# Keys straight from SBUF into the score operands, a second key buffer, and a different order of one batch, in a gated cross-attention and expert kernel

## The chip, the cores and the metric

One core of one Trainium2 chip. Times are device microseconds of one launch of the whole kernel; the span is the part that the hardware profiler covers, from the first to the last instruction. TensorE (PE; its weight loads are PEld), VectorE (DVE), ScalarE (ACT), GpSimd (POOL) and SyncE (SP, which issues nearly all DMAs here) run in parallel and meet at semaphores.

## The reference

Sixteen batches of 112 rows of 256 numbers attend to 375 context rows each, with 16 heads of 16 dims. Then each row goes through a shared expert and through one of eight routed experts.

```python
x = x + tanh(g_xattn[0]) * xattn(_layernorm(x), ctx, ctx, Wq, Wk, Wv, Wo, bo)   # x (16,112,256), ctx (16,375,256)
#   q, k, v = x @ Wq.T, ctx @ Wk.T, ctx @ Wv.T   in 16 heads of 16
#   softmax(q k^T / 4) v, then @ Wo.T + bo
x = x + tanh(g_ffn[0]) * ffn(_layernorm(x), ...)
#   normed = layernorm * ln_w + ln_b; top-1 of 8 experts by normed @ router_w
#   hidden + silu(xe @ gate) * (xe @ up) @ down  of the chosen expert  + the same of a shared expert
```

## The kernel before

Three stages follow one another: a first stretch (weights turned, the layer norm and the query projections of all batches, the keys of the first batches; to about 58 us), the attention (one batch after another, to about 312 us), and the experts (from there to the end). The change is in the attention and in what feeds it in the first stretch.

**Scores.** Queries and keys are each split into three bf16 parts whose sum is the float32 value. A score is the sum of the six products of parts that matter, so one matmul with a contraction of 6 x 16 = 96 rows gives it: `qst` and `kst` ("stacks") hold for each head six blocks of 16 dims, the part of each block by `Q_PARTS` and `K_PARTS`. Two more rows of `kst` are ones, and two of `qst` take the negated row maximum in two bf16 parts, so that the exponential needs no subtraction. There are two stacks of each, for even and odd batches (`p`).

**How the keys get there.** `project_k` makes the keys of one half (eight heads, `o` or `hh`) in PSUM with 128 partitions (16 dims x 8 heads). `first_part` (ScalarE), `rest` (VectorE), `second_part` (ScalarE) and `third_part` (GpSimd) write the three parts into `kp`. SP's `store_keys` writes them to DRAM (`k_parts_dram`), and `load_keys` reads them back in three DMAs of 3, 2 and 1 parts, rows of 6,000 B, into `kst`, once the stores have landed (`k_out`) and the stack is free (`sc_done`, in `load_stack`). Queries take the same way; their store writes all six blocks, and one DMA per half loads a batch, in pieces of 224 B.

**One batch on TensorE** (`batch(b, p)`), in its written order; `sc hh c` is a block of scores of eight heads against one chunk of 128 keys (line L623), `max` a matmul of one head of the next batch for its maximum (L600), which VectorE reduces (L1314):

```
sc 0 0 | max 0,1 | turn_max(b, 1) | values(b-1, 1) | max 2,3 | project_k(b+2, 0)
sc 0 1 | max 4,5 | project_k(b+2, 1)
sc 0 2 | max 6,7 | project_v(b+1), two chunks
sc 1 0 | max 8,9 | turn_max(b+1, 0) | project_v(b+1), third chunk
sc 1 1 | max 10,11 | output(b-1) | max 12,13 | turn_ctx(b+3), first half
sc 1 2 | max 14,15 | turn_ctx(b+3), second half | values(b, 0)
```

Two PSUM banks take the maxima in turn, so a `max` matmul waits for the reduction two heads before it (`red`). `turn_max` (L610) transposes the split maxima `mparts`, which `split_max` makes from eight reductions. `output` (L649) shares its bank with `turn_max`; VectorE's `add_attention` follows it. `scores` waits for the exponential of the block before (`exp_ok`).

**VectorE's order** in a batch: maxima 0, 1; `turn_out(b-1)`; maxima 2, 3; rest of the keys, half 0; maxima 4, 5; `turn_back`; rest of the keys, half 1; maxima 6, 7; `split_max`; maxima 8, 9; `put_values`; maxima 10, 11; `add_attention(b-1)`; maxima 12 to 15; `split_max`; rest of the context of `b+3` (L1222); statistics (L1255). The middle ten batches run in hardware loops of two batches each.

**SP's order** in a batch: both key stores of `b+2`; for each half the wait for the stack, one query load and three key loads; the context of `b+4`; and in turn the weights of an expert (`eu`, `ed`, 512 KB each) or cleared rows for the expert stage.

Functions that the diff touches, and their callers:

## Time and profile before

| | |
|---|---|
| median of 3 runs | 534.2 us (532.03 to 537.34) |
| the profiled execution | 532.84 us, its span 531.1 us |
| mean granted TensorE clock in it | 0.982 |
| PE busy | 475.1 us (89%), 4548 matmuls |
| DVE busy | 386.5 us (73%) |
| ACT busy | 267.2 us (50%) |
| POOL busy | 165.1 us (31%) |
| DMA | 75.42 MB, mean 142 GB/s |

Busy times are shares of the whole span over three stages with different limits. Matmuls are pipelined and their ends are modelled, so a busy PE is not PE at its peak. Idle time of an engine that nobody waits for costs nothing.

### The profile page before, as it was taken

The page shows a single profiled execution, that of the slowest core. Times are in us where ns is not written, and L with a number is a line of the kernel's source. Part 1 is how long each engine was busy: PE and PEld are TensorE (multiplying, and loading weights), DVE is VectorE, ACT ScalarE, POOL GpSimd, SP SyncE. Part 2 cuts the span into 40 slices and gives each one's busy share as a digit, 9 for nine tenths or more (in the row PEclk, how much of TensorE's full clock was granted, in tenths as well). Part 3 has the DMA queues.
Part 4 walks back from the last instruction along what each step waited for, and adds up shares of the span by engine and source line. Part 5 has one row for each costly group of instructions (what it writes and reads, how often), then busy time and mean ns, then how long its engine had stood idle before and what let it go on. Part 6 is the DMA issues. An engine that isn't in the chain of part 4 may idle for free.

```text
span 531.1 us, 13410 instructions
## 1 busy us (share of the span) xinstructions
PE 475.1 (89%) x4548; PEld 385.8 (73%) x4549; DVE 386.5 (73%) x859; ACT 267.2 (50%) x409; POOL 165.1 (31%) x169
## 2 busy tenths in 40 slices
PE   4677589999999999999999888799999999999992
PEld 3454468877788778777788666678887788888882
DVE  4895577887878778777879978976633777777761
ACT  2441566655666556655666365112113566666650
POOL 6432112220122102211124534542065245454542
PEclk9999699999999999999999999989999999999998
DMA  8989776598676976878866960081133221222200
GB/s 205 216 203 213 244 151 167 137 237 186 149 212 170 220 176 147 206 173 197 200 166 156 243 217 1 1 316 36 35 104 100 68 77 53 72 68 66 72 20 0
DMA packets 79459, 75.42 MB, mean 142 GB/s; under 512 B 31083, under 2 KB 70336, under 8 KB 79426
## 3 DMA queue, kind: packets, MB, share of 16 engines
q1 hardware_dynamic: 76642, 69.46, 52.4%
q0 software_dynamic: 2784, 5.52, 3.3%
q8 instruction: 20, 0.33, 0.3%
q14 instruction: 13, 0.11, 0.1%
HBM read 52.53 MB, written 23.91 MB: 144 GB/s over the span
## 4 chain that ended last, share of the span: by engine, by line
PE 44%; DVE 16%; DMA 14%; issue 8%; SPq 7%; POOL 7%; ACT 2%; DVEq 0%; POOLq 0%; ACTq 0%
DMA kst<-k_parts_dram 9%; PE single L893 7%; PE single L862 6%; PE single L874 6%; DVE negmax L1314 5%; PE single L641 4%; PE pair L490 3%; PE single L600 3%; POOL sorted_rows_dram L1824 3%; POOL kp L1732 3%; PE single L649 3%; DMA k_parts_dram<-kp 3%; SPq L366 2%; PE single L519 2%; PE single L765 2%
## 5 line engine op out<-in xcount | busy, mean ns | idle before, releaser
L1314 DVE TENSOR_REDUCE negmax<-single 112x1 f32<-112x375 f32 x256 | 126.8, 537 | 10.7 <-PE single L600 9.3
L1024 ACT ACTIVATE pT<-pair 128x896 f32<-128x896 f32 (+1 forms) x96 | 88.0, 917 | 36.1 <-PE pair L623 36.1
L600 PE MATMUL single<-kst,qst 96*112 96x375 bf16 x256 | 71.0, 344 | 19.1 <-DVE negmax L1314 9.7
L1787 POOL TENSOR_TENSOR scaled<-turned,rec 128x448 f32<-128x448 f32 x16 | 15.1, 941 | 177.1 <-DVE rec L1332 177.1
L623 PE MATMUL pair<-qst,kst 98*128 98x112 bf16 x768 | 54.8, 215 | 3.3 <-ACT qst L930 2.1
L600 PEld LDWEIGHTS single<-kst,qst 96*112 96x112 bf16 x256 | 28.4, 130 | 38.8 <-DVE negmax L1314 20.9
L623 PEld LDWEIGHTS pair<-qst,kst 98*128 98x128 bf16 x768 | 41.3, 99 | 13.4 <-issue 7.7
L519 PE MATMUL single<-ctxT,wkT 128*128 128x376 f32 x192 | 44.0, 369 | 2.9 <-ACT ctxT L930 1.7
L641 PE MATMUL single<-pT,vst 128*17 128x112 f32 (+1 forms) x1536 | 45.8, 260 | 0.0
L1840 POOL DMA_INDIRECT out<-resid,who x21 | 30.6, 1459 | 47.8 <-DVE resid L1651 45.5
L531 PE MATMUL single<-wvT,ctxT 128*128 128x256 f32 (+1 forms) x288 | 42.9, 293 | 0.0
L1732 POOL TENSOR_TENSOR kp<-kr,kp 128x375 bf16<-128x375 f32 x32 | 28.0, 877 | 41.1 <-ACT kp L930 41.1
L893 PE MATMUL single<-ed,hrT 128*128 x168 | 39.8, 380 | 0.8 <-ACT hrT L930 0.8
L641 PEld LDWEIGHTS single<-pT,vst 128*17 128x17 f32 (+1 forms) x1536 | 37.5, 97 | 3.1 <-ACT pT L1024 2.3
L1089 ACT ACTIVATE silu<-single 128x448 f32<-128x448 f32 x16 | 8.7, 546 | 60.8 <-PE single L765 53.2
L519 PEld LDWEIGHTS single<-ctxT,wkT 128*128 128x128 f32 x192 | 35.1, 202 | 4.0 <-ACT ctxT L930 1.9
L531 PEld LDWEIGHTS single<-wvT,ctxT 128*128 128x128 f32 (+1 forms) x288 | 36.4, 186 | 1.6
L930 ACT ACTIVATE qst<-single 2x896 bf16<-2x896 bf16 x32 | 29.1, 910 | 10.8 <-PE single L610 9.8
L893 PEld LDWEIGHTS single<-ed,hrT 128*128 128x128 f32 x168 | 30.3, 190 | 4.3 <-issue 1.0
L930 ACT ACTIVATE kp<-single 128x375 bf16<-128x375 f32 x32 | 15.5, 485 | 31.0 <-PE single L519 30.8
L862 PE MATMUL single<-tg_round,xsT 128*128 128x512 f32 x84 | 30.1, 439 | 1.0 <-issue 0.5
L649 PE MATMUL single<-woT,att 128*112 128x256 f32 x128 | 30.4, 379 | 0.0
(180 smaller groups left out, 923.7 us busy)
## 6 DMA issues: line engine op xcount, KB each, us to landing
k_parts_dram<-kp SPq DMA_DIRECT2D x32, 281.2 KB, 3.4
kst<-k_parts_dram SPq DMA_DIRECT2D x32, 281.2 KB, 4.9
kst<-k_parts_dram SPq DMA_DIRECT2D x32, 187.5 KB, 4.9
qst<-q_parts_dram SPq DMA_DIRECT2D x30, 168.0 KB, 5.1
cin<-in_ctx SPq DMA_DIRECT2D x16, 256.0 KB
eu<-in_L_ffn_up_w SPq DMA_DIRECT2D x8, 512.0 KB, 6.4
ed<-in_L_ffn_down_w SPq DMA_DIRECT2D x8, 512.0 KB, 7.1
eg<-in_L_ffn_gate_w SPq DMA_DIRECT2D x8, 512.0 KB, 6.9
```

The lines of the kernel that those rows point to most:

```text
L519: mm = nc.tensor.matmul((b4, b5)[o][:, 0:NK + 1], wkT[:, w, k, o * P:(o + 1) * P], ctxT[p][:, c, k, :], start=(n + k == 0), stop=(n + k == 3))
L531: mm = nc.tensor.matmul((b4, b5)[o][0:n, (c % 2) * D:(c % 2 + 1) * D], ctxT[p][:, a, k, k0:k0 + n], wvT[:, w, k, :], start=(j + k == 0), s ...
L600: nc.tensor.matmul((b2, b3)[h % 2][0:S, 0:NK], qst[p][0:ROWS, h * S:(h + 1) * S], kst[p][0:ROWS, h * NK:(h + 1) * NK], start=True, stop=Tr ...
L623: mm = nc.tensor.matmul(pair[:, at:at + S], kst[p][:, hd * NK + k0:hd * NK + k0 + P], qst[p][:, hd * S:(hd + 1) * S], start=True, stop=True)
L641: mm = nc.tensor.matmul(b6[32 * j:32 * j + VW, col:col + S], vst[p][0:n, c, hh * HH + h, :], pT[hh][0:n, c, h * S:(h + 1) * S], start=(c = ...
L649: mm = nc.tensor.matmul(b7[0:S, 0:D], att[:, g * S:(g + 1) * S], woT[:, g, :], start=(g == 0), stop=(g == 3))
L862: mm = nc.tensor.matmul(b3, xsT[:, a, k * P:(k + 1) * P], tg[w][:, k * FF:(k + 1) * FF], start=(n + k == 0), stop=(n + k == 3))
L893: mm = nc.tensor.matmul(b7[:, 0:D], hrT[:, f * P:(f + 1) * P], ed[:, bass.ds(e, 1), f, :].rearrange("p a d -> p (a d)"), start=(f == 0), s ...
L930: return nc.scalar.activation(o, i_, ACT.Copy, scale=scale)
L1024: nc.scalar.activation(pT[hh][0:n, c, :].rearrange("p (a n) -> p a n", a=2), pair[0:n, :].rearrange("p (a n) -> p a n", a=2)[:, :, 0:4 * S ...
L1314: nc.vector.tensor_reduce(negmax[:, h:h + 1], (b2, b3)[h % 2][0:S, 0:NK], AX.X, ALU.max, negate=True).then_inc(red, 1)
L1732: nc.gpsimd.tensor_tensor(kp[:, o, 2, :], kr[:, o, :], kp[:, o, 1, :], ALU.subtract).then_inc(k3_ok, 1)
```

## The change

- Two buffers of key parts, for even and odd batches (`kp0`, and `kp1` in the room of the last expert's weights in `eu` and `ed`, whose load waits for the last keys).
- From the third batch on keys do not pass DRAM: `spread_keys` sends each of the six blocks of a half from `kp` to its 16 partitions of `kst`, six DMAs of 93.8 KB (pieces of 750 B) per half. The first two batches still go through DRAM; their store writes all six blocks (three DMAs) and one DMA loads them.
- Queries: the store writes three parts instead of six blocks, ordered by batch (pieces of 224 B instead of 896 B); the load takes three DMAs per half, in rows of 1,792 B. `K_PARTS` and `Q_PARTS` change places for it.
- SP's order: queries and keys of half 0, context, queries and keys of half 1.
- TensorE: `output` moves to the fourth block of scores, between maxima 8, 9 and 10, 11; the third chunk of `project_v` and `turn_max(b+1, 0)` move to the fifth block; `values(b, 0)` is cut in two, before and after the last block of scores. VectorE and ScalarE follow in the same sense.

```diff
-K_PARTS = [0, 1, 2, 0, 1, 0]
-Q_PARTS = [0, 0, 0, 1, 1, 2]
+K_PARTS = [0, 0, 0, 1, 1, 2]
+Q_PARTS = [0, 1, 2, 0, 1, 0]
...
-        k_dram = nc.dram_tensor("k_parts_dram", [B, 2, PARTS, HD, HH, NK], BF16).ap()
-        q_dram = nc.dram_tensor("q_parts_dram", [2, NPAIR, HD, HH, T], BF16).ap()
+        k_dram = nc.dram_tensor("k_parts_dram", [2, 2, NPAIR, HD, HH, NK], BF16).ap()
+        q_dram = nc.dram_tensor("q_parts_dram", [2, B, PARTS, HD, HH, S], BF16).ap()
...
-        kp = sb("kp", [P, 2, PARTS, NK], BF16, scope=s1)
+        kp0 = [sb(f"kp0{o}", [P, PARTS, NK], BF16, scope=s1) for o in range(2)]
+        kp1 = [w[:, E - 1].rearrange("p k f -> p (k f)").bitcast(BF16)[:, 0:PARTS * NK].rearrange("p (t n) -> p t n", n=NK)
+               for w in (eu, ed)]
+        kp = (kp0, kp1)
...
-            def store_keys(b, o):
+            def store_first_keys(b, o):
                 sp.wait_ge(k3_ok, 2 * b + o + 1)
-                sp.dma_start(k_dram[bass.ds(b, 1), o].rearrange("a t d e k -> (d e) (a t) k"), kp[:, o, :, :])\
-                    .then_inc(k_out[o], 16)
-            def load_keys(b, p, hh):
-                sp.wait_ge(k_out[hh], 16 * b + 16)
-                src = k_dram[bass.ds(b, 1), hh]
+                row = 0
+                for part, n in enumerate((3, 2, 1)):
+                    sp.dma_start(k_dram[b, o, row:row + n].rearrange("t d e k -> (d e) t k"),
+                                 kp[b][o][:, part:part + 1, :].broadcast_to([P, n, NK])).then_inc(k_out[o], 16)
+                    row += n
+            def load_first_keys(b, o):
+                sp.wait_ge(k_out[o], 16 * PARTS * (b + 1))
+                sp.dma_start(kst[b][0:ROWS, o * HH * NK:(o + 1) * HH * NK],
+                             k_dram[b, o].rearrange("t d e k -> (t d) (e k)")).then_inc(k_in[b][o], 16)
+            def spread_keys(b, p, o):
+                sp.wait_ge(k3_ok, 2 * b + o + 1)
+                for n, part in enumerate(K_PARTS):
+                    sp.dma_start(kst[p][n * HD:(n + 1) * HD, o * HH * NK:(o + 1) * HH * NK].rearrange("d (e k) -> d e k", k=NK),
+                                 kp[p][o][:, part, :]).then_inc(k_in[p][o], 16)
+            def load_queries(b, p, hh):
+                need(sp, sc_done, 6 * b - 12 + 3 * hh + 3)
+                src = q_dram[hh, bass.ds(b, 1)]
                 row = 0
                 for n in (3, 2, 1):
-                    sp.dma_start(kst[p][row:row + n * HD, hh * HH * NK:(hh + 1) * HH * NK],
-                                 src[:, 0:n].rearrange("a t d e k -> (a t d) (e k)")).then_inc(k_in[p][hh], 16)
+                    sp.dma_start(qst[p][row:row + n * HD, hh * HQ:(hh + 1) * HQ],
+                                 src[:, 0:n].rearrange("a t d e q -> (a t d) (e q)")).then_inc(q_in[p][hh], 16)
                     row += n * HD
-            def load_queries(b, p, hh):
-                sp.dma_start(qst[p][0:ROWS, hh * HQ:(hh + 1) * HQ].rearrange("p (e q) -> p e q", q=S),
-                             q_dram[hh, :, :, :, bass.ds(b * S, S)].rearrange("t d e q -> (t d) e q"))\
-                    .then_inc(q_in[p][hh], 16)
-            def load_stack(b, p, hh):
-                sp.wait_ge(sc_done, 6 * b - 12 + 3 * hh + 3)
-                load_queries(b, p, hh)
-                load_keys(b, p, hh)
             def store_queries(g):
                 for o in range(2):
                     sp.wait_ge(q3_ok, 2 * g + o + 1)
-                    row = 0
-                    for part, n in enumerate((3, 2, 1)):
-                        sp.dma_start(q_dram[o, row:row + n, :, :, g * GT:(g + 1) * GT].rearrange("t d e q -> (d e) t q"),
-                                     qp[g % 2][o][:, part:part + 1, :].broadcast_to([P, n, GT])).then_inc(q_out[g % 2][o], 16)
-                        row += n
+                    for part in range(PARTS):
+                        sp.dma_start(q_dram[o, GB * g:GB * g + GB, part].rearrange("b d e q -> (d e) b q"),
+                                     qp[g % 2][o][:, part, :]).then_inc(q_out[g % 2][o], 16)
...
             def batch(b, p):
                 if exists(b + 2):
-                    store_keys(b + 2, 0)
-                    store_keys(b + 2, 1)
-                    load_stack(b + 2, p, 0)
-                    load_stack(b + 2, p, 1)
+                    load_queries(b + 2, p, 0)
+                    spread_keys(b + 2, p, 0)
                 if exists(b + 4):
                     load_ctx_after(b + 4, p)
+                if exists(b + 2):
+                    load_queries(b + 2, p, 1)
+                    spread_keys(b + 2, p, 1)
...
+                if e == E - 1:
+                    for o in range(2):
+                        sp.wait_ge(k_in[1][o], 8 * NPAIR * (B - 2) + 16)
...
-                need(pe, x2_ok, b - 2 + hh)
+                need(pe, x2_ok, b - 1)
...
-            def values(b, p, hh):
+            def values(b, p, hh, halves=(0, 1)):
...
-                for g in range(2):
+                for g in halves:
...
                 scores(b, p, 1, 0)
                 maxima(8, 9)
+                if not first:
+                    output(b - 1, 2 * b + 2)
+                maxima(10, 11)
+                scores(b, p, 1, 1)
+                if nxt:
+                    project_v(b + 1, 1 - p, (2,), keys + 1)
+                maxima(12, 13)
                 if nxt:
                     turn_max(b + 1, 1 - p, 0)
-                    project_v(b + 1, 1 - p, (2,), keys + 1)
-                scores(b, p, 1, 1)
-                maxima(10, 11)
-                if not first:
-                    output(b - 1, 2 * b + 3 if nxt else 2 * B)
-                maxima(12, 13)
                 if exists(b + 3):
                     turn_ctx(b + 3, 1 - p, i + 1 + p, 0)
+                values(b, p, 0, (0,))
                 scores(b, p, 1, 2)
                 maxima(14, 15)
                 if exists(b + 3):
                     turn_ctx(b + 3, 1 - p, i + 1 + p, 1)
-                values(b, p, 0)
+                values(b, p, 0, (1,))
...
-            def first_part(b, o):
+            def first_part(b, p, o):
                 act.wait_ge(kmm, 2 * b + o + 1)
-                need(act, k_out[o], 16 * b)
-                copy(kp[:, o, 0, :], (b4, b5)[o][:, 0:NK]).then_inc(k1_ok, 1)
-            def second_part(b, o):
+                if isinstance(b, int) and b < 4:
+                    need(act, k_out[o], 16 * PARTS * (b - 1))
+                else:
+                    act.wait_ge(k_in[p][o], 8 * NPAIR * (b - 2 - p) + 16)
+                copy(kp[p][o][:, 0, :], (b4, b5)[o][:, 0:NK]).then_inc(k1_ok, 1)
...
                 if nxt:
                     put_values(b + 1, 1 - p)
                 exps(b, 1, 0)
+                exps(b, 1, 1)
                 if nxt:
                     put_max(b + 1, 1 - p, 0)
-                exps(b, 1, 1)
                 if exists(b + 3):
                     round_ctx(b + 3, 1 - p, 0)
                 exps(b, 1, 2)
...
-                    maxima(b + 1, (0, 1))
+                    maxima(b + 1, (0, 1, 2, 3))
                 if not first:
                     turn_out(b - 1)
-                if nxt:
-                    maxima(b + 1, (2, 3))
                 if exists(b + 2):
-                    rest(b + 2, 0)
+                    rest(b + 2, p, 0)
                 if nxt:
                     maxima(b + 1, (4, 5))
+                if exists(b + 2):
+                    rest(b + 2, p, 1)
+                if nxt:
+                    maxima(b + 1, (6, 7))
                 if not first:
                     turn_back(b - 1)
-                if exists(b + 2):
-                    rest(b + 2, 1)
                 if nxt:
-                    maxima(b + 1, (6, 7))
                     split_max(b + 1, 0)
                     maxima(b + 1, (8, 9))
-                    put_values(b + 1, 1 - p)
-                    maxima(b + 1, (10, 11))
                 if not first:
                     if isinstance(b, int) and b == 1:
                         ve.wait_ge(tanh_ok, 1)
                     add_attention(b - 1)
                 if nxt:
+                    maxima(b + 1, (10, 11))
+                    put_values(b + 1, 1 - p)
                     maxima(b + 1, (12, 13, 14, 15))
```

## Rows read from the trace of the kernel before

**Rows 1.** Busy time by stretch: span, time, busy of each engine, PEclk, DMA share, GB/s.

```profile
0.00:58.26 58.26, 35.74 (x168) 24.18 (x170) 39.34 (x112) 20.73 (x46) 24.55 (x39) 0.97 0.92 222
93.90:280.63 186.73, 178.05 (x2425) 146.26 (x2421) 146.66 (x331) 114.23 (x165) 29.65 (x33) 1.00 0.77 184
```

**Rows 2.** Waits from 93.90 to 280.63 us: total us, times, longest.

```profile
PEld single L600 <- DVE negmax L1314: 6.2, 21, 0.3
PEld single L610 <- DVE mparts L1323: 5.7, 11, 0.5
...
PE single L600 <- DMA kst<-k_parts_dram: 4.7, 7, 0.9
```

**Rows 3.** Chain of waits, 160 to 200 us: start, length, what.

```profile
172.87 6.07 DMA kst<-k_parts_dram
```

**Rows 4.** Timeline of TensorE, third batch: start, length, what, [idle before <- releaser].

```profile
93.90 0.57 PE L623 MATMUL pair<-qst,kst 98*128 98x112 bf16 x8
...
96.37 0.53 PE L600 MATMUL single<-kst,qst 96*112 96x375 bf16 x2
...
99.56 0.57 PE L623 MATMUL pair<-qst,kst 98*128 98x112 bf16 x8
...
101.79 0.57 PE L623 MATMUL pair<-qst,kst 98*128 98x112 bf16 x8
...
102.85 0.55 PE L610 MATMUL single<-identb,mparts 112*2 112x112 bf16 x8 [0.17 <-DVE mparts L1323]
...
104.15 0.57 PE L623 MATMUL pair<-qst,kst 98*128 98x112 bf16 x8
...
104.88 1.89 PE L649 MATMUL single<-woT,att 128*112 128x256 f32 x8
...
107.26 0.56 PE L623 MATMUL pair<-qst,kst 98*128 98x112 bf16 x8
...
108.58 0.49 PE L490 MATMUL single<-ident,cin 128*128 128x128 f32 x3
...
110.28 0.57 PE L623 MATMUL pair<-qst,kst 98*128 98x112 bf16 x8
```

**Rows 5.** Timeline of VectorE around the end of that batch.

```profile
107.33 2.00 DVE L1314 TENSOR_REDUCE negmax<-single 112x1 f32<-112x375 f32 x4
...
109.78 1.00 DVE L1222 TENSOR_TENSOR ctxT<-single,ctxT 128x375 fp32r<-128x375 f32 x2
110.70 0.42 DVE L1255 BATCH_NORM_STATS2 st<-xall  x1
```

**Rows 6.** Timeline of SP, first stretch: DMA issues.

```profile
24.84 7.76 SPq L395 DMA_DIRECT2D qst<-qp  x12
```

**Rows 7.** Timeline of SP, third and fourth batch.

```profile
100.90 2.25 SPq L358 DMA_DIRECT2D k_parts_dram<-kp  x2
...
104.23 1.46 SPq L366 DMA_DIRECT2D kst<-k_parts_dram  x3
...
112.51 0.41 SPq L435 DMA_DIRECT2D eu<-in_L_ffn_up_w  x1
113.11 0.40 SPq L435 DMA_DIRECT2D ed<-in_L_ffn_down_w  x1
```

**Rows 8.** DMA issues: count, KB each, median us to landing.

```profile
kst<-k_parts_dram SPq DMA_DIRECT2D x32, 187.5 KB, 4.9
...
eu<-in_L_ffn_up_w SPq DMA_DIRECT2D x8, 512.0 KB, 6.4
ed<-in_L_ffn_down_w SPq DMA_DIRECT2D x8, 512.0 KB, 7.1
...
kst<-k_parts_dram SPq DMA_DIRECT2D x32, 93.8 KB, 5.6
...
qst<-qp SPq DMA_DIRECT2D x12, 28.0 KB, 3.3
```

**Rows 9.** Timeline of ScalarE, first stretch.

```profile
53.44 0.54 ACT L930 ACTIVATE qp<-pair 128x448 bf16<-128x448 f32 x1 [7.08 <-DMA q_parts_dram<-qp]
```

More of the change, by code:

```diff
@@ L593, in max_scores @@
                     if h % HH == 0:
-                        pe.wait_ge(k_in[p][h // HH], 24 * (b - p) + 48)
+                        pe.wait_ge(k_in[p][h // HH], 8 * NPAIR * (b - p) + 16)
                         if isinstance(b, int) and b == 0:
@@ L642, in values @@
                                                   pT[hh][0:n, c, h * S:(h + 1) * S], start=(c == 0), stop=(c == 2))
-                mm.then_inc(pv_done, 1)
+                if 1 in halves:
+                    mm.then_inc(pv_done, 1)
             def output(b, turns):
@@ L988, in _ @@
             for o in range(2):
-                first_part(0, o)
-            second_part(0, 0)
+                first_part(0, 0, o)
+            second_part(0, 0, 0)
             put_weight(2, wqT[:, :, :], b2, 2)
-            second_part(0, 1)
+            second_part(0, 0, 1)
             act.wait_ge(wT_done, 3)
@@ L1001, in _ @@
             for o in range(2):
-                first_part(1, o)
+                first_part(1, 1, o)
             for o in range(2):
-                second_part(1, o)
+                second_part(1, 1, o)
             q_first(1, 0)
@@ L1038, in batch @@
                 if exists(b + 2):
-                    first_part(b + 2, 0)
+                    first_part(b + 2, p, 0)
                 exps(b, 0, 1)
                 if exists(b + 2):
-                    second_part(b + 2, 0)
-                    first_part(b + 2, 1)
+                    second_part(b + 2, p, 0)
+                    first_part(b + 2, p, 1)
                 exps(b, 0, 2)
                 if exists(b + 2):
-                    second_part(b + 2, 1)
+                    second_part(b + 2, p, 1)
                 if nxt:
@@ L1110, in _ @@
             act.wait_ge(vmm, 2 * B)
-            for o in range(2):
-                act.wait_ge(k_out[o], 16 * B)
+            for p in range(2):
+                for o in range(2):
+                    act.wait_ge(k_in[p][o], 8 * NPAIR * (B - 2) + 16)
             round_shared(rw_hi, rw_raw)
@@ L1287, in _ @@
             group_statistics(0)
-            rest(0, 0)
+            rest(0, 0, 0)
             norm_x(0)
-            rest(0, 1)
+            rest(0, 0, 1)
             rest_wv()
@@ L1302, in _ @@
             for o in range(2):
-                rest(1, o)
+                rest(1, 1, o)
             norm_x(2)
@@ L1788, in scale_out, with batch @@
                                         ALU.mult).then_inc(scaled_ok, 1)
-            def batch(b):
+            def batch(b, p):
                 scale_out(b - 1)
                 if exists(b + 2):
-                    third_part(b + 2, 0)
-                    third_part(b + 2, 1)
+                    third_part(b + 2, p, 0)
+                    third_part(b + 2, p, 1)
             for o in range(2):
-                third_part(2, o)
-            batch(1)
-            with pool.Fori(2, B - 3) as b:
-                batch(b)
-            batch(B - 3)
+                third_part(2, 0, o)
+            batch(1, 1)
+            with pool.Fori(1, B // 2 - 2) as i:
+                batch(2 * i, 0)
+                batch(2 * i + 1, 1)
+            batch(B - 4, 0)
+            batch(B - 3, 1)
             rsqrt(2 * G, slice(0, B - GB))
-            batch(B - 2)
+            batch(B - 2, 0)
             shift(0)
             base(0)
-            batch(B - 1)
+            batch(B - 1, 1)
             shift(1)
```

25 lines of the change are left out of this document (13 added, 12 removed).

## The prediction

> **What bounds the kernel now.** I read the profile from coarse to fine. First the stretches: the chip spends 186.73 us on the eleven batches from the third to the thirteenth, 16.98 us each, with the TensorE clock at 1.00 and TensorE busy for 178.05 of them [rows 1]. So attention is a TensorE pipeline with short gaps, and a change there is worth what gaps it closes, not what an engine's busy time falls by. Next the list of waits of that same window [rows 2]: TensorE waited 4.7 us in seven pieces for keys landing in `kst`, 6.2 us in 21 pieces (its weight loads) for VectorE's maxima, and 5.7 us in eleven pieces for the split maximum `mparts`. Then the chain of waits: in the batches where keys are late it runs through the last key load, 6.07 us from issue to landing [rows 3]. That 6 us is no gain to be had; only the part by which it ends after TensorE is free counts. The timeline gives it: the third batch, where no key was late, took 110.28 - 93.90 = 16.38 us [rows 4]. Eleven of those are 180.2 us, so late keys and small change cost 186.7 - 180.2 = 6.5 us, 0.6 per batch.
>
> **Where the remaining gaps of a good batch are.** A block of scores followed by two maxima takes 104.88 - 104.15 = 0.73 us when nothing waits. Before `turn_max` it takes 102.85 - 101.79 = 1.06, and before the second `turn_ctx` 108.58 - 107.26 = 1.32 [rows 4]. The losses are 0.33 us (the split maximum comes after eight reductions) and 0.59 us (VectorE first waits for `output` and adds the attention, and only then starts on four reductions, [rows 5]): 0.92 us per batch.
>
> **The order of the batch.** The change moves `turn_max` of the next batch three blocks later, `output` one block earlier, and cuts the first value product in two halves around the last block of scores. Both waits just named lose their cause: the split is then some 3 us old when TensorE asks for it, and the add runs before the reductions of heads 10 to 15. TensorE's own path is 16.38 - 0.92 = 15.46 us. What is late next is VectorE across the batch boundary. From the start of the last two maxima: 0.45 for matmul and hand-over, 1.00 for two reductions (half of the 2.00 of four), 0.45 to the rest of the context (109.78 less the end of the four), 0.92 and 0.42 for that rest and the statistics, 1.00 for the next batch's first two reductions [rows 5], and some 0.1 for hand-overs: 4.35 us. TensorE comes to its fourth maximum after 0.33 (pair), 0.42 (context) and 0.64 (half of the 1.28 of the values; the two make 110.28 - 108.58), 96.37 - 93.90 = 2.47 and 0.16: about 4.0 [rows 4]. So 0.35 to 0.45 us come back at maxima 2 and 3. Two other places have next to no slack: `output` needs `att`, which VectorE now makes just before, and the first scores of the next batch need the last exponential, whose block of scores then starts 1.8 us ahead instead of 3.0 (110.28 - 107.26, less the 0.59 and the half of the values that goes in front of it). I put 0.1 on both together. A batch with keys in time: 15.46 + 0.4 + 0.1 = 16.0 us. From both sides: 15.5 if VectorE catches up, 16.4 if the edges each cost 0.2 to 0.3.
>
> ScalarE's moved `put_max` stands behind one more exponential; it is wanted only by the next batch's first scores, over 1 us later. The new wait of `first_part` on `k_in` is for keys that landed a batch earlier; behind it are the exponentials, but it never holds. Swapping the lists of parts changes no instruction.
>
> **The keys.** Before, per batch: two stores, two loads of queries and six loads of keys by SP. The keys pass DRAM, so one landing stands behind another. After: six loads of queries and twelve pieces of keys straight from SBUF, each 93.8 KB into 16 partitions. Issue: the first queries are spread in the same form today, twelve in 7.76 us, 0.65 each [rows 6]; three loads in rows take 1.46 [rows 7]. SP issues for 2 x (1.6 + 3.9) + 1.1 for the context + 0.9 for weights = 13 us of 16: it fits, but each half needs 5.5 us after its wait. The third parts are ready before that (the store that waits for the first of them goes at 100.90, 7.0 into the batch, [rows 7]).
>
> How long a piece takes in transfer has no row, so I bound it. The large weight loads land 6.4 and 7.1 us after issues 0.60 apart [rows 7, 8], 512 KB in 1.3 us; at that rate 93.8 KB is 0.24 us, and issue (0.65) sets the pace. The other end: the smallest key load, which has the same size and also writes 16 partitions, lands 5.6 us after issue, the 187.5 KB one ahead of it 4.9, with issues some 0.45 apart: 1.15 us for the narrow one. I take 0.9, nearer to the narrow row, less a part because that load also read DRAM behind two others. The price matters beyond one transfer, as all pieces go through one queue in order.
>
> With 0.9 and a batch of 16.0 us: scores of the first half end 5.66 + 0.6 = 6.3 into the batch, queries go until 7.9, the first piece at 8.0 lands 3.3 later as its narrow relative does [rows 8], and the sixth 5 x 0.9 after that: 15.8. TensorE wants it at 16.0 + 0.4, so 0.4 is left after the semaphore. Second half: scores end at 14.6, first piece issued 16.3, sixth landed 24.1, wanted at 24.7. Both just fit. In every second batch the 1 MB of an expert's weights stands between them and the next batch's keys: 24.1 + 2.6 + 0.7 + 6 x 0.9 = 32.8 against 32.2, where 0.7 is for the 168 KB of queries (0.4 at the weights' rate, 2.0 at the narrow load's; most of them go to 32 and 48 partitions). I charge 0.6 us to five batches, 3.0 us. At 0.24 the charge is nothing; at 1.15 every batch is late by 0.9 or more.
>
> **The first 58 us.** The key stores there grow by four halves of 281 KB, 1.1 MB, and SP gets some four more issues (1.8 us); the query stores that ScalarE waits for 7.08 us at 53.44 [rows 9] shrink by four halves of 336 KB, 1.3 MB. At 222 GB/s with the DMA engines 0.92 busy [rows 1] that is +5 and -6 us of transfer, neither all on the path. I take +1, between -4 (-6 + 1.8) and +7 (5 + 1.8). The Trainium skill, page "DMA: Bandwidth & Descriptors", section "Specifications", wants 512 B or more in a transfer and has shorter ones read, modified and written. The query stores go from pieces of 896 B to 224 B, so by that rule the upper end, +7, is nearer; no row of before stores to DRAM in pieces of 224 B.
>
> **The sum.** Against the profiled execution of 532.84 us (the median of the runs is 534.2, 0.3% above): 11 x (16.98 - 16.0) = -10.7; weights ahead of keys +3.0; first stretch +1; batches outside the window and the expert stage 0: 526.1, so **526 us**.
>
> **Rivals.** *Narrow pieces fill the queue.* Twelve pieces at 1.15 are 13.8 us per batch; queries, context and, averaged, weights and cleared rows are 1.4 MB, 3.6 us at the weights' rate. 17.4 us exceeds the 16.98 of before, and no order of TensorE helps: +0.4 per batch at once and +1.5 if the other loads also wait at their present speed, with +1 for the start 538 to 550, say 541. It decides from about (16.98 - 3.6) / 12 = 1.1 us per piece. For it: the row of the narrow load; against: a third of the key bytes (the stores) vanishes. The Trainium skill, page "SBUF — State Buffer", section "Door 1: The DMA port swizzle", says that bandwidth depends on how many of the 16 ports the partitions reach, and has partitions 0 to 15 on four of them at 104 GB/s measured; by it a piece would be 0.92 us (estimate from that page), the sum about the same 526, and two transfers at once would not pass each other. The narrow key load's row agrees in direction.
> *Pieces are cheap.* Then nothing is late, no 3.0, and the lighter queue helps the start: 532.8 - 10.7 - 1 = 521, down to 516 with batches at 15.6. For it: 0.24 from the weights' rows.
> *The order gives nothing.* VectorE at the boundary, `att` and the exponential take all of the 0.92, weights take 3.0 of the keys' 11 x 0.6 = 6.6, and the start costs 3 instead of 1: 532.8 - 6.6 + 3.0 + 3 = 532, between 529 and 536.
>
> **Chances and range.** Forecast 0.45 (520 to 531), cheap pieces 0.15, order gives nothing 0.2, queue full 0.2. Range: 517 to 540. About 1% is what a measurement of this kernel can tell from no change: faster (under 527.5) is cheap pieces and two thirds of the forecast, with a little from elsewhere, 0.48; slower (over 538) nearly all of the full queue, 0.2; the rest 0.32.
>
> **What would show it.** Windows of one batch: 16.0 to 16.1 us, and some 16.6 where weights were loaded in the batch before. In the waits: `mparts` gone, maxima waiting 0.4 us at the second pair only; `kst` waited for only after weights. DMA share at 0.77 or above although bytes fall: narrow pieces; down at 0.55: cheap ones. The steps fail if TensorE waits for `kst` in every batch, if ScalarE waits over 10 us at the fourth group's queries, or if the exponential or `att` holds a block of TensorE.

## The result and the profile after

The changed kernel took 531.37 us (median of 14 runs, 527.66 to 535.19), the kernel before 536.95 beside it (14 runs, 532.03 to 539.31): ratio 0.9929, 95% interval 0.9902 to 0.9956. Every ratio here counts the fast runs of each kernel alone (those at most 1.5% above its fastest), so it is not the quotient of the medians (0.9896 here). In a later series, with profiles of both taken again, it was 0.9886 (0.9837 to 0.9935). So the change gains 0.7 to 1.1%. The forecast of 526 us was 1.3% below the profiled execution that it was made against (532.84 us) and 1.5% below the median of the runs then (534.2). A stage by stage table of two profiled executions of each kernel shows where the time went. A batch's stage runs from its first block of scores to that of the next batch.

| stage, us | before | before, 2nd | after | after, 2nd |
|---|---|---|---|---|
| to the first scores | 58.26 | 58.37 | 61.72 | 63.05 |
| 1st batch | 17.89 | 18.83 | 17.74 | 18.17 |
| 2nd batch | 17.75 | 17.99 | 15.80 | 16.21 |
| 3rd to 13th | 186.73 | 187.10 | 179.72 | 179.37 |
| 14th batch | 15.82 | 15.79 | 15.83 | 15.82 |
| 15th batch | 16.24 | 16.23 | 18.65 | 17.25 |
| 16th batch and router | 34.69 | 38.25 | 36.88 | 38.86 |
| shared expert's products to the end | 183.71 | 183.88 | 184.20 | 183.79 |
| span | 531.1 | 536.4 | 530.6 | 532.5 |

The windows of the changed kernel (stretch, time, busy of PE, PEld, DVE, ACT, POOL, granted TensorE clock, DMA share, GB/s), the first two beside [rows 1]:

```profile
0.00:61.72 61.72, 38.87 (x169) 26.46 (x171) 39.39 (x112) 20.84 (x46) 24.70 (x39) 0.91 0.95 197
95.26:274.98 179.72, 177.72 (x2424) 144.94 (x2421) 142.50 (x331) 113.06 (x166) 30.36 (x33) 1.00 0.85 154
290.82:309.47 18.65, 16.33 (x203) 13.09 (x204) 15.03 (x35) 7.93 (x9) 6.72 (x4) 0.82 0.94 245
309.47:329.41 19.94, 15.74 (x244) 11.23 (x245) 15.38 (x44) 11.41 (x16) 7.69 (x4) 0.91 0.12 41
```

The eleven batches gained 7.0 us. DMA engines there are 0.85 busy at 154 GB/s instead of 0.77 at 184: fewer bytes, more engine time. Five of the batches take about 16.06 us, the other six 16.30 to 16.85, mostly in turn. The waits of that window, against [rows 2]: `mparts` is gone, and TensorE and its weight loads wait for keys 2.0 us in all.

```profile
PE single L611 <- DMA kst<-eu: 0.9, 3, 0.4
PE single L611 <- DMA kst<-ed: 0.5, 2, 0.3
PE single L611 <- DMA kst<-kp: 0.2, 1, 0.2
```

```profile
PEld single L611 <- DVE negmax L1332: 3.1, 13, 0.3
...
PEld single L611 <- DMA kst<-ed: 0.4, 1, 0.4
```

The pieces in the list of DMA issues (count, KB, median us to landing), beside [rows 8]:

```profile
kst<-kp SPq DMA_DIRECT2D x84, 93.8 KB, 3.7
...
kst<-eu SPq DMA_DIRECT2D x42, 93.8 KB, 4.9
kst<-ed SPq DMA_DIRECT2D x42, 93.8 KB, 4.4
```

Two stages lost. First, SP's timeline ahead of the first scores: the key stores of the second batch go at 37.81 to 41.2, SP waits for their landing before each load of first keys (43.88, 47.67), and only then, at 49.74, come the query stores of the second group (a group is four batches).

```profile
37.81 1.63 SPq L365 DMA_DIRECT2D k_parts_dram<-eu  x3
39.49 1.70 SPq L365 DMA_DIRECT2D k_parts_dram<-ed  x3
...
43.88 0.34 SPq L371 DMA_DIRECT2D kst<-k_parts_dram  x1
44.26 1.35 SPq L386 DMA_DIRECT2D qst<-q_parts_dram  x3
47.67 0.31 SPq L371 DMA_DIRECT2D kst<-k_parts_dram  x1
48.03 1.35 SPq L386 DMA_DIRECT2D qst<-q_parts_dram  x3
49.42 0.28 SPq L421 DMA_DIRECT2D woT<-in_L_xattn_bo  x1
49.74 12.40 SPq L395 DMA_DIRECT2D q_parts_dram<-qp  x16
```

In the kernel before, the loads of the second batch's keys go at 41.10 and 43.09, and these query stores at 45.88:

```profile
41.10 1.26 SPq L366 DMA_DIRECT2D kst<-k_parts_dram  x3
...
43.09 1.56 SPq L366 DMA_DIRECT2D kst<-k_parts_dram  x3
...
45.88 14.19 SPq L387 DMA_DIRECT2D q_parts_dram<-qp  x18
```

The list of DMA issues from 36 to 62 us shows how long key stores took to land, the slowest of the changed kernel and then those of the kernel before (count, KB, median us from issue to landing):

```profile
k_parts_dram<-ed SPq DMA_DIRECT2D x1, 93.8 KB, 7.1
```

```profile
k_parts_dram<-kp SPq DMA_DIRECT2D x2, 281.2 KB, 5.3
```

ScalarE, which reuses the query buffer once these have landed, waits 9.90 us instead of 7.08 [rows 9]:

```profile
57.02 0.54 ACT L944 ACTIVATE qp<-pair 128x448 bf16<-128x448 f32 x1 [9.90 <-DMA q_parts_dram<-qp]
```

Second, the 15th batch and the router. TensorE's timeline has two gaps there, both behind VectorE. In the 8 us that begin at the end of the first, the granted clock is 0.60 on average, so for most of them at the lower of its two levels (1.2 GHz); the window rows stand behind the timeline:

```profile
295.05 0.82 PE L611 MATMUL single<-kst,qst 96*112 96x375 bf16 x2 [1.71 <-DVE negmax L1332]
...
316.90 1.45 PE L763 MATMUL single<-xfT,rw_hi 128*8 128x448 f32 x4 [2.26 <-DVE xfT L1451]
```

```profile
290.82:295.05 4.23, 2.52 (x67) 1.99 (x67) 4.16 (x14) 1.83 (x2) 0.00 (x0) 1.00 0.43 105
295.05:303.05 8.00, 7.46 (x46) 6.26 (x47) 6.77 (x14) 3.29 (x4) 5.59 (x4) 0.60 1.10 228
```

VectorE normalises the first four batches for the experts between the 14th and the 15th (1.37 + 1.66 us), and the maxima that TensorE waits for come behind that.

### The profile page after: what moved, and what is told of

Same layout as the page of the kernel before. It is cut to its first block, busy times and chain, and to the rows that moved or that the text cites. A ratio compares the mean times of both kernels' runs of the same rounds, so it can differ in the third digit from the quotient of the medians.

```text
span 530.6 us, 13471 instructions
## 1 busy us (share of the span) xinstructions
PE 480.9 (91%) x4548; PEld 389.2 (73%) x4549; DVE 382.8 (72%) x859; ACT 266.2 (50%) x409; POOL 166.3 (31%) x169
## 4 chain that ended last, share of the span: by engine, by line
PE 68%; DMA 9%; DVE 9%; SPq 8%; issue 3%; ACT 1%; POOL 1%; DVEq 0%; ACTq 0%; POOLq 0%
PE single L907 7%; PE single L611 7%; PE pair L634 6%; PE single L876 6%; PE single L888 6%; PE single L542 5%; PE single L530 5%; PE single L779 5%; PE single L661 5%; PE single L652 5%; SPq L378 3%; PE pair L501 3%; DMA kst<-ed 3%; PE single L793 3%; PE pair L793 3%
## 5 line engine op out<-in xcount | busy, mean ns | idle before, releaser
L611 PE MATMUL single<-kst,qst 96*112 96x375 bf16 x256 | 69.8, 344 | 14.8 <-DVE negmax L1332 10.3
L652 PE MATMUL single<-pT,vst 128*17 128x112 f32 (+1 forms) x1536 | 48.9, 260 | 0.0
L542 PE MATMUL single<-wvT,ctxT 128*128 128x256 f32 (+1 forms) x288 | 44.6, 302 | 0.0
L542 PEld LDWEIGHTS single<-wvT,ctxT 128*128 128x128 f32 (+1 forms) x288 | 38.3, 196 | 0.0
L1635 DVE TENSOR_TENSOR tg_rest<-eg,tg_round 128x1024 fp32r<-128x1024 f32 x21 | 25.7, 1225 | 4.7 <-PE single L876 4.4
L1852 POOL DMA_INDIRECT resid<-resid_dram,who x21 | 21.6, 1029 | 17.7 <-DMA resid_dram<-xall 8.3
## 6 DMA issues: line engine op xcount, KB each, us to landing
kst<-kp SPq DMA_DIRECT2D x84, 93.8 KB, 3.7
kst<-eu SPq DMA_DIRECT2D x42, 93.8 KB, 4.9
kst<-ed SPq DMA_DIRECT2D x42, 93.8 KB, 4.4
```

What stands on the lines that cost most here:

```text
L542: mm = nc.tensor.matmul((b4, b5)[o][0:n, (c % 2) * D:(c % 2 + 1) * D], ctxT[p][:, a, k, k0:k0 + n], wvT[:, w, k, :], start=(j + k == 0), s ...
L611: nc.tensor.matmul((b2, b3)[h % 2][0:S, 0:NK], qst[p][0:ROWS, h * S:(h + 1) * S], kst[p][0:ROWS, h * NK:(h + 1) * NK], start=True, stop=Tr ...
L652: mm = nc.tensor.matmul(b6[32 * j:32 * j + VW, col:col + S], vst[p][0:n, c, hh * HH + h, :], pT[hh][0:n, c, h * S:(h + 1) * S], start=(c = ...
```

## The experiments

In the expectations "batches 3 to 13" are the third to the thirteenth; "batch 13", "14" and "15" are the code's indices (14th, 15th, 16th). Ratios are to the kernel before on the same chip. `keys_only` holds the new way of the queries too; the two were not parted.

**One part alone.** `order_only` is the kernel before with the new lists of PE, VectorE and ScalarE; `keys_only` the changed kernel with the old ones. E.g. on TensorE:

```diff
                 scores(b, p, 1, 0)
                 maxima(8, 9)
-                if nxt:
-                    turn_max(b + 1, 1 - p, 0)
+                if not first:
+                    output(b - 1, 2 * b + 2)
+                maxima(10, 11)
```

> The kernel before with the new order of the batch alone; keys go through DRAM as before. My theory: the order shortens TensorE's own path by 0.5 us per batch, but the keys' chain of store and load begins at the same scores and then ends later against a faster TensorE, so batches 3 to 13 stay between 16.6 and 17.0 us (0 to -4 us in eleven); and the order, not the keys, brings the fall of the clock in the batches 14 and 15 (+4 to +5 us), because VectorE's two normalisations then stand where it has no slack. Sum against before: 0 to +5 us. First block of scores at 58.3 as before. Rival 'the end belongs to the keys': clock 1.00 in batch 14, sum -4 to 0. Rival 'the order carries the gain alone': batches at 16.3 or less.

> The changed kernel with the batch order of before; keys straight from SBUF through two buffers. My theory: batches in which keys are in time take the 16.4 us of the third batch of before, those after weights some 0.3 us more, so 16.5 on average, -5 us in eleven; the first block of scores is 3.5 us late as in the changed kernel; no fall of the clock in batches 14 and 15, because the order of before leaves VectorE slack there. Sum against before: -1 to -3 us. Rival 'the end belongs to the keys': clock 0.8 in batch 14 and +2 to +4 us in all. Rival 'the order is nothing': batches at 16.3 as in the changed kernel.

`order_only`: 528.44 us, 0.9896 (0.9859 to 0.9932); `keys_only`: 532.12, 0.9961 (0.9923 to 1.0). The windows of the eleven batches and the waits for keys or `mparts`, first of order only:

```profile
92.48:271.79 179.31, 177.17 (x2425) 144.51 (x2421) 141.84 (x331) 112.73 (x166) 29.69 (x33) 1.00 0.78 192
```

```profile
PE single L600 <- DMA kst<-k_parts_dram: 1.7, 4, 0.7
```

and of keys only:

```profile
95.44:275.50 180.06, 175.60 (x2425) 145.97 (x2421) 146.75 (x331) 114.18 (x165) 30.27 (x33) 1.00 0.83 154
```

```profile
PEld single L621 <- DVE mparts L1338: 6.4, 11, 0.6
PEld single L611 <- DVE negmax L1329: 6.2, 21, 0.3
```

In these profiles each part alone takes nearly the whole gain of the eleven batches: 7.4 and 6.7 us, both together 7.0. My theory that keys through DRAM would be late again in the new order missed here (16.30 us per batch, 16.6 to 17.0 expected), but one profile does not settle it. Two later kernels also have the new order and keys through DRAM (`order_early` and `three_moves_dram`, below); their eleven batches took 185.16 and 181.84 us, and TensorE waited 6.3 and 3.2 us for keys. The nine profiles with keys straight from SBUF and the weights sent as before lie between 179.17 and 180.49.

```profile
87.95:273.11 185.16, 178.61 (x2425) 145.99 (x2421) 142.13 (x331) 112.72 (x166) 29.68 (x33) 0.99 0.78 186
```

Only the kernel with new keys starts late (60.75 us to the first scores, 57.78 with the order alone): the loss there belongs to the new way of keys and queries. The clock of the 15th batch came out the other way round than expected: it stayed at 1.00 with the order alone (16.45 us) and was 0.90 with the keys alone (17.41 us), in one execution each. TensorE's gap ahead of the second pair of maxima there is 0.49 us in the kernel before, 1.12 with the order alone, 0.96 with the keys alone and 1.71 with both:

```profile
299.94 0.82 PE L600 MATMUL single<-kst,qst 96*112 96x375 bf16 x2 [0.49 <-DVE negmax L1314]
```

```profile
291.80 0.82 PE L600 MATMUL single<-kst,qst 96*112 96x375 bf16 x2 [1.12 <-DVE negmax L1317]
```

```profile
294.81 0.82 PE L611 MATMUL single<-kst,qst 96*112 96x375 bf16 x2 [0.96 <-DVE negmax L1329]
```

**Why the order alone sufficed in that profile.** One step of VectorE feeds the second key store earlier in the new order. Moved alone:

```diff
-                if not first:
-                    turn_back(b - 1)
                 if exists(b + 2):
                     rest(b + 2, 1)
+                if not first:
+                    turn_back(b - 1)
```

> The kernel before with one step of VectorE moved: the second half's rest of the keys ahead of the turning back of the attention (0.63 us) instead of behind it. It asks why the new order alone brought keys in time although they still went through DRAM. Theory 'the place of that step': the second store of the keys is issued some 0.5 us earlier, and with it land the queries and keys queued behind it; TensorE's waits for keys in batches 3 to 13 fall from 5.5 us to under 3, the batches from 16.98 to 16.6 to 16.8, the time by 2 to 4 us. Rival 'the queue has the same work, and the shorter batch itself does it': waits for keys stay at 4.5 to 6 us, batches at 16.9 to 17.0, the time within 1 us of before.

535.16 us, 0.9998 (0.9964 to 1.0032); TensorE still waits 5.3 us for keys. That theory fell too. One guess is left, and it was not tried alone. In `keys_only` a batch opens with 3.86 us from its first to its second block of scores, in the changed kernel with 4.10 also where no key is late, and in `order_only` with 3.98 to 4.78. VectorE's lateness at the boundary, which the prediction priced at 0.35 to 0.45, may hide keys that land up to that much late. In `order_early` and `three_moves_dram` it did not hide them.

**The first stretch.**

```diff
             load_ctx_after(3, 1)
+            store_queries(1)
             for o in range(2):
                 load_first_keys(1, o)
...
-            for g in range(1, G):
+            for g in range(2, G):
                 store_queries(g)
```

> The changed kernel with SP sending the second group's query stores ahead of the first keys' loads of the second batch (one call moved up). My theory: the stores of the group's first half then go some 5 us earlier (44 instead of 49.7 us), ScalarE's 9.9 us wait at the fourth group's queries shrinks to 4 to 6, and the first block of scores comes at 56 to 58 instead of 61.7: -4 us against the changed kernel, so some -1.5% against before. Rival 'the DMA queue is full there': the stores land no earlier for being issued earlier, first scores at 61 or later, no gain. Rival 'the clock takes it': scores start earlier, but TensorE's clock in 30 to 80 us falls, and the third batch begins less than 1.5 us earlier.

524.85 us, 0.9834 (0.9795 to 0.9874). SP, then ScalarE:

```profile
42.21 4.96 SPq L395 DMA_DIRECT2D q_parts_dram<-qp  x6
47.22 0.55 SPq L371 DMA_DIRECT2D kst<-k_parts_dram  x1
```

```profile
48.78 0.54 ACT L945 ACTIVATE qp<-pair 128x448 bf16<-128x448 f32 x1 [2.71 <-DMA q_parts_dram<-qp]
```

First scores come at 53.50 instead of 61.72. The stores were late because of their place on SP, behind two waits for landings. The same on the order-only kernel:

> The kernel before with the new order of the batch and with the second group's query stores sent ahead of the keys' loads of the second batch; keys through DRAM. The first block of scores came at 57.8 with the order alone, and at 53.5 where the changed kernel had these stores sent early. Theory: both gains add: first scores at 53 to 55, batches 3 to 13 at 16.3, so 3 to 5 us below the order alone, ratio to before 0.980 to 0.984. Rival 'the first stretch is bound elsewhere in this form of the stores': first scores at 57 or later, ratio 0.989.

528.59 us, 0.9801 (0.9741 to 0.986), first scores at 53.13 us. So in either form of the stores the stretch can end at 53. But here the fifth batch took 20.10 us, with a wait of 2.4 us for keys from DRAM.

**The last batches: the executions and the gaps.** Both kernels profiled again:

> The kernel before, unchanged, profiled a second time. It tells whether the profiled execution that the forecast was made against was a usual one. Theory 'its end was lucky': TensorE's clock stood at 1.00 there through batches 14 and 15, but in all five kernels profiled since, the two batches and the router's entry take some 4 to 5 us more; if so, this execution shows 53 to 57 us from the start of batch 14 to the first shared product (50.9 in the first profile) and a span of 532 to 536 us. Rival 'the new order or the new keys bring the fall': 50.5 to 51.5 us again. Batches 3 to 13 at 16.9 to 17.0 us in both cases.

> The changed kernel, unchanged, profiled a second time and timed beside the others on one chip. Expected: first block of scores at 61 to 62 us, batches 3 to 13 at 16.3 to 16.4 us with every second one some 0.5 longer, 54 to 57 us from the start of batch 14 to the first shared product, and a ratio to before of 0.990 to 0.996. If the fall of the clock at the end was luck, 51 us there and a span of 526.

538.16 us in one run, and 532.05. The kernel before, at the gap ahead of the router's first product, in its first and then in its second execution: the same idle time, and a clock of 1.00 in the one (2.4 GHz), 0.50 in the other (1.2 GHz). In the second the window begins inside the gap (319.40 to 321.01), so the clock had fallen before the gap was over.

```profile
319.39 0.97 PE L749 MATMUL single<-xfT,rw_hi 128*8 128x448 f32 x4 [1.61 <-DVE xfT L1434]
```

```profile
318.69:324.69 6.00, 5.17 (x42) 3.60 (x42) 3.91 (x11) 3.83 (x6) 5.66 (x3) 1.00 0.00 0
```

```profile
321.01 1.65 PE L749 MATMUL single<-xfT,rw_hi 128*8 128x448 f32 x4 [1.61 <-DVE xfT L1434]
```

```profile
320.31:326.31 6.00, 5.30 (x20) 3.17 (x21) 2.46 (x5) 2.95 (x4) 5.65 (x3) 0.50 0.00 0
```

So the execution that the forecast was made against was a lucky one, by 3.6 us in the stage of the 16th batch and the router. In both executions of the changed kernel the gap there is 2.26 us. Then the gap of the 15th batch, first by moving both normalisations late:

```diff
+                    if isinstance(b, int) and b == B - 2:
+                        normalise(0)
                     add_attention(b - 1)
...
                     put_values(b + 1, 1 - p)
+                    if isinstance(b, int) and b == B - 2:
+                        normalise_again(0)
```

> The changed kernel with VectorE's two normalisations of the first twelve batches moved from the boundary of batches 13 and 14 into batch 14 (the one ahead of adding the attention, the other behind the values). My theory: the 1.7 us gap of TensorE at 293.3 us goes, its clock stays at 1.00 in that batch (16.2 us instead of 18.65) and into the expert stage (31.6 from batch 15 to its first tile instead of 33.9): -3 to -5 us against the changed kernel, some -1.5% against before. Rival 'the gap only moves': 1 to 2.5 us of VectorE's work is then waited for later in the batch, and the clock falls there; within 1 us of the changed kernel. Rival 'luck of the profiled execution': the clock fell by itself, and the times agree with those of the changed kernel within 0.3%.

533.22 us, 0.9975 (0.994 to 1.001): the gap only moved, as the rival said, and cost more than the rival's 1 us. The 15th batch was good, but GpSimd's work on the normalised rows began later and held the next normalisation by 2.14 us; the 16th batch and the router took 42.14 us.

```profile
291.26:307.84 16.58, 14.49 (x202) 10.78 (x203) 13.55 (x36) 7.81 (x9) 2.83 (x2) 1.00 0.92 231
307.84:332.10 24.26, 16.79 (x248) 11.84 (x245) 16.55 (x43) 11.41 (x16) 11.60 (x7) 0.86 0.19 64
```

Its VectorE idled 1.10 us ahead of heads 2 and 3 and 1.75 behind the split; `split_norm` puts them there:

```diff
                     maxima(b + 1, (0, 1))
+                    normalise(0)            # in batch 14 alone
                     maxima(b + 1, (2, 3))
...
                     split_max(b + 1, 0)
+                    normalise_again(0)      # in batch 14 alone
```

> The changed kernel with VectorE's two normalisations of the first twelve batches put into its own idle places of batch 14: the first (1.37 us) between the reductions of heads 0 and 1 and those of heads 2 and 3, where it idled 1.1 us in the kernel that moved both late, the second (1.66 us) behind the split of the maxima, where it idled 1.75. Theory: TensorE's gap of 1.7 us in batch 14 shrinks under 0.6, the clock stays at 1.00 there and the batch takes 16.1 to 16.4 us (18.65 and 17.25 before this edit); the gap of 2.3 us in batch 15 stays, and its clock falls as before, so the whole gains 1 to 2.5 us against the changed kernel. Rival 'the clock does not hang on that gap': batch 14 at 17 us or more at a clock under 0.95.

527.46 us, 0.9911 (0.9884 to 0.9939). That ratio is not told from the changed kernel's (0.9929 and 0.9886), but in the profile the 15th batch took 15.92 us, at full clock:

```profile
289.70:305.62 15.92, 13.94 (x203) 10.65 (x204) 13.53 (x35) 7.81 (x9) 6.77 (x4) 1.00 0.90 220
```

And the gap ahead of the router:

```diff
-            exps(last, 0, 1)
             round_xf(0)
+            exps(last, 0, 1)
...
-            turn_out(B - 2)
             rest_shared(rw_lo, rw_raw, rw_hi, 1)
-            turn_back(B - 2)
             rest_xf(0)
+            turn_out(B - 2)
+            turn_back(B - 2)
```

> The changed kernel with the rounded tokens for the router made earlier in batch 15: ScalarE rounds them ahead of an exponential, VectorE takes their rest ahead of turning the products of batch 14 instead of behind. TensorE waited 2.26 us for them, and its clock was 0.84 to 0.91 from there to the shared expert. Theory: they are ready some 2 us earlier, the gap falls under 0.8 us, the clock stays at 1.00 from batch 15 to the first shared product, which takes 34 to 35 us instead of 36.9 to 38.9, so 2 to 4 us of gain. Rival 'the next wait takes its place' (the attention of batch 14, now later): a gap of 1.5 us or more ahead of its output projection, clock still under 0.92, gain under 1 us.

529.71 us, 0.9951 (0.9921 to 0.9982). The 2.26 us gap went, but others took its place (the 16th batch and the router took 37.30 us, no gain). The rival held for the gaps; the clock, though, stayed at 1.00 through the router and was 0.86 only later. TensorE's timeline:

```profile
313.79 1.98 PE L661 MATMUL single<-woT,att 128*112 128x256 f32 x8 [0.53 <-DVE att L1355]
317.04 0.38 PE L501 MATMUL single<-ident,lgT 8*112 8x8 f32 x4 [1.27 <-DVE lgT L1456]
...
322.54 0.98 PE L763 MATMUL single<-xfT,rw_hi 128*8 128x448 f32 x4 [1.76 <-DVE xfT L1451]
```

This run also kept the 1.71 us gap of the 15th batch, with the same busy time ahead of it, and the clock stayed at 1.00 (16.44 us instead of 18.65). Of the four profiles with that gap (1.70 or 1.71 us) the clock fell in the 15th batch in three; in the five profiles with `split_norm`'s edit, here and below, it stayed at 1.00:

```profile
294.13 0.82 PE L611 MATMUL single<-kst,qst 96*112 96x375 bf16 x2 [1.71 <-DVE negmax L1332]
```

```profile
289.90:294.13 4.23, 2.52 (x67) 1.99 (x67) 4.16 (x14) 1.83 (x2) 0.00 (x0) 1.00 0.47 109
294.13:302.13 8.00, 7.26 (x56) 5.29 (x57) 7.92 (x16) 3.24 (x4) 5.60 (x4) 1.00 1.11 224
```

**Together.** The early query stores, the split normalisations and the router's tokens first, on the changed kernel and on the order-only one:

> The changed kernel with the query stores sent early, the normalisations split and the router's tokens first, together. Theory: the gains add, 7 (first stretch) + 1.5 + 3 = 10 to 12 us against the changed kernel: 519 to 522 us, a ratio to before of 0.970 to 0.975. Rival 'the clock falls elsewhere': one of the two gaps at the end returns in another place, 523 to 525.

> The same three moves on the kernel with the new order and the keys sent through DRAM as before. It tells what the keys sent straight from SBUF are worth once nothing else hides it. From the order-only run: batches 3 to 13 at 16.3 us in either form, the first stretch 53 us in either, batch 2 longer by 1.1 us where keys pass DRAM. Theory: within 2 us of the same kernel with keys from SBUF, 520 to 524. Rival 'keys from SBUF carry part of the gain': 525 or more, with TensorE waiting over 5 us for keys in batches 3 to 13.

> The kernel with the three moves a second time, on the chip of the run beside it and with a profile of its own. TensorE's clock at one and the same gap stood at 1.00 in one execution and at half in another (the kernel before, profiled twice; the gap of 1.71 us in batch 14 of the kernel with the router's tokens first). Theory 'a gap opens the chance of a fall': where the gap is gone (batch 14) the clock is 1.00 again and the batch takes 15.6 to 15.8 us; where gaps of 1.3 to 1.8 us remain (batch 15), the clock may be 1.00 or lower. Rival 'luck in batch 14 too': a clock under 0.95 in batch 14.

522.31 us, 0.9816 (0.977 to 0.9862), and 523.15, 0.9827 (0.9778 to 0.9875); on another chip 522.02, 0.9783 (0.9732 to 0.9834). The 15th batch took 15.63 and 15.38 us at clock 1.00 in the two profiles of the first. Within 1 us of each other, keys from SBUF or through DRAM are not told apart by the time. In the profiles the eleven batches took 179.65 and 181.84 us, the latter with a wait of 1.9 us for keys in the fifth batch, which took 19.52 us. The six times of the kernel with keys through DRAM lie in two groups, 520.5 to 521.61 and 524.68 to 525.88, and the profiled execution (525.66) is of the upper one; whether that batch parts them is not shown.

**The weights ahead of the keys.**

```diff
-                expert(i - 1)
+                expert(i - 1, ((eu, up_w),))
                 batch(2 * i + 1, 1)
+                expert(i - 1, ((ed, down_w),))
```

> The kernel with the three moves, and the 1 MB of an expert's weights, which SP sends in one go in every second batch ahead of the next keys, sent as 0.5 MB in each batch. It asks whether these weights are what makes every second batch 0.5 us longer where keys come straight from SBUF. Theory: with half the bytes ahead of them the keys land some 1.3 us earlier, within the slack, so batches 3 to 13 all take 16.0 to 16.1 us, 176.5 to 177.5 us in eleven against 179.6, and TensorE's waits for keys vanish: 519 to 520 us, 2 to 3 below the same kernel without this edit. Rival 'the narrow pieces are late by themselves, in the batches of one parity': the longer batches stay, 522.

519.9 us, 0.9748 (0.9699 to 0.9798), the fastest (522.02 for the same kernel without this edit, on the same chip; the intervals overlap). The same edit with keys through DRAM was not tried. Ten of the eleven batches took 16.03 to 16.16 us, the last 15.73, and no wait for keys is left:

```profile
89.26:266.04 176.78, 176.78 (x2424) 144.35 (x2421) 142.35 (x331) 113.05 (x166) 30.34 (x33) 1.00 0.83 157
```

## Why the prediction was wrong, by its steps

- **Batch with keys in time, 16.0 us:** the sum was right, its terms in part by luck. Such batches took 16.06 and 16.07, and the waits for `mparts` are gone. But 0.24 came back at the first maxima (4.10 against 3.86) where 0.35 to 0.45 was priced, so by the same sum 0.36 came back elsewhere (16.06 - 15.46 - 0.24), where 0.1 was put. The two misses cancel.
- **Price of a piece, 0.9 us:** near. In the changed kernel's trace, pieces issued 0.64 us apart land mostly 0.8 to 1.0 apart, and over the six pieces of a half the mean is 0.65 to 0.91. So *Pieces are cheap* and *Narrow pieces fill the queue* both fell; the DMA share of 0.85 says the same. The Trainium skill, page "SBUF — State Buffer", section "Door 1: The DMA port swizzle", led to 0.92 (an estimate from that page); most of the landing times agree with it.
- **Weights ahead of keys, +3.0:** right. The eleven batches are 179.72 - 11 x 16.06 = 3.1 us above eleven good ones, and splitting the weights brought 179.42 to 179.65 down to 176.78. Together -7.0 and -7.7 were measured where -10.7 + 3.0 = -7.7 stood.
- **How the two parts share it:** wrong in part, without effect on the sum. I counted late keys as cured by the new way of the keys alone; the order alone brought 7.4 us in one profile. With keys through DRAM two other profiles kept only 1.6 and 4.9 us of the gain, so the order does not cure them every time.
- **First stretch, +1:** mis-sized, and so a step that failed; it was +3.5 and +4.7. Four other profiles with the same new way of keys and queries, and these stores in the same place, ended the stretch at 59.79 to 61.10, so +1 was too low in each. The step weighed bytes (+5, -6 us, "neither all on the path") and four issues. It missed that SP issues in order: the bigger key stores land up to 7.1 us after issue, SP waits for that, and the second group's query stores stand behind the wait, from 45.88 to 49.74. The early stores took 8.2 us off. TensorE's clock does not set this stretch: it ended at 58.37 at a clock of 0.93 in the kernel before, and with the early stores at 53.50 at 0.94 and at 53.48 at 1.00. The bytes saved did not bring their 6 us either: the DMA engines were 0.95 busy at 197 GB/s through the longer stretch, against 0.92 at 222 before. The Trainium skill, page "DMA: Bandwidth & Descriptors", section "Specifications", on transfers under 512 B had put me nearer to the upper end, +7. The sizes measured lie between the two. The runs do not bear out short pieces as the cause: with the stores moved, pieces of 224 B end the stretch at 53.50, those of 896 B at 53.13. Whether the short pieces made the key stores behind them land later was not tried alone.
- **"Batches outside the window and the expert stage 0":** failed. The second batch gained 1.9 (TensorE waited 1.4 us for keys in it before and not after); the 15th lost 1.0 to 2.4 us, the 16th and the router 0.6 to 2.2. For the 15th `split_norm` shows the cause: VectorE's slack there covered two normalisations, and both parts of the change spend it (gaps of 1.12 and 0.96 us alone, 1.71 together). With the old order and the new keys the batch is longer (17.41 us), with the old order and late keys it is not (16.24): there the wait for keys lay beside the normalisations. For the 16th and the router, TensorE's gap of 2.26 us instead of 1.61 agrees with the 0.6; the rest of the 2.2 goes with the lower clock of the first profile (0.91 instead of 1.00). Why VectorE is later there was not followed.
- **The reference:** the profiled execution of before was 0.8% below the median of later runs (536.95), and up to 3.6 us of that is the clock of its router stage. A forecast worked out from this execution is that much too low for a usual one.

With the second executions, whose routers are alike, the sum is 4.7 - 0.7 - 1.8 - 7.7 + 1.0 + 0.6 = -3.9 us, 0.7%. The time of 531.37 us lies next to the rival *The order gives nothing* (532), but that is chance: its batches were to gain 3.6 us, and they gained 7.0 and 7.7, while the start and the end lost more than it said. What stays open is by what the order makes late keys cheap in some executions, and why the clock falls at a gap in one execution and not in the next.

## What to carry to other kernels

For each transfer that a change makes bigger, look for the wait on its landing, and for everything the same queue issues behind that wait. When a change spends an engine's slack, look for the rare work (here once in sixteen batches) that this slack covered. Time each part alone: two parts that cure the same lateness don't add. Here 7.4 and 6.7 us alone made 7.0 together, and 10.0 (186.73 - 176.78) once the weights no longer stood ahead of the keys.

## What the runs showed of the hardware that was not expected

A TensorE gap of the same length, with the same work ahead of it, came with the half clock in one execution and with the full one in another: 1.61 us (0.50 and 1.00 in 6 us), 1.71 us (0.60 and 1.00 in the next 8). One profiled execution therefore doesn't price a gap. With the gap of 1.7 us the 15th batch took 16.44 us at full clock, and 17.25 to 18.65 where the clock fell: 0.8 to 2.2 us for the clock, or nothing beyond the gap itself. And with the keys in pieces into 16 partitions the DMA engines were busier for their bytes: 0.85 / 154 against 0.77 / 184 per GB/s is 1.3 times as much per byte, over all transfers of the eleven batches.
